# An audio tower on one core: the third norm's centring of chunk 2 joined with the fourth norm's variance of chunk 1, and new orders on every engine

## The chip, the cores and the metric

The kernel runs on one core of a Trainium2 chip. The metric is the device time of one execution in microseconds, the median of three runs. Engines are named as in the profile: PE (TensorE, the products) with PEld (its weight loads), DVE (VectorE), ACT (ScalarE), POOL (GpSimd) and SP (SyncE, which issues the DMAs).

## The reference

Sixty-four sequences of 375 frames with 16 features are cut into patches, and the tokens (64 numbers each, 45 per sequence) go through two layers:

```python
h = _L0_tok_ref(x, ...)                       # patches @ W, layer norm
h = h + _L0_attn_ref(_layernorm(h), ...)      # softmax attention, batch norm, relu, + its input
h = h + _L0_ffn_ref(_layernorm(h), ...)       # one expert of 32 by argmax, 64 -> 16 -> 64
h = h + _L1_attn_ref(_layernorm(h), ...)      # phases: tanh, cos and sin, running sums
h = h + _L1_ffn_ref(_layernorm(h), ...)       # shared net + best 2 of 4 experts

def _layernorm(x, axis=-1, eps=1e-05):
    m = jnp.mean(x, axis=axis, keepdims=True)
    v = jnp.var(x, axis=axis, keepdims=True)
    return (x - m) / jnp.sqrt(v + eps)
```

The batch norm in the first attention takes its mean and variance over all tokens of all sequences, so nothing behind it can start before all of the attention is done.

## The kernel before, in words

A token's 64 numbers lie in the partitions. The 64 sequences are two halves of 32, one in partitions 0 to 63 and one in 64 to 127 (`half[0]`, `half[1]`), and four chunks of 8 sequences along the free dimension, so that a tensor of one chunk is 128 x 360 numbers (CW = 360). There are no loops over time: each of the five engine programs is one list of calls, written out by hand or by a search, such as `variance(3, 1)` (norm 3, chunk 1), and each engine works through its list in order. Engines wait for each other by semaphores.

A layer norm has five steps. `centre(i, src, c)` (lines 342 and 345) multiplies the chunk by a centring matrix into the PSUM tile `cen{i}`; `square(i, c)` (ScalarE, line 937) squares it; `variance(i, c)` (line 368) multiplies the square by a matrix of means into the tile `var{i}`; `log_variance` and `deviation` (ScalarE, lines 943 and 947) make the inverse deviation; and `normalise` (VectorE, line 1385) multiplies it in. The fourth norm's results go on to `gate_logits` (line 607), `shared_first` and `expert_first`.

The matrices of the norms are the same 64 x 64 block for both halves. Where `crosses(i)` holds (norms 3 and 4), the centring is written as two products of 64 x 64, each on a quarter of the array: half h is read and the result goes into half 1 - h. `variance_and_centre(i, a, src, c)` (lines 357 and 359) gives the variance of chunk a and the centring of chunk c of the same norm: four products, one on each quarter, straight for the variance and crossed for the centring. A product of f32 stands as two instructions in the trace.

Every tile of PSUM is in one of eight banks. `psum_plan()` lists for each bank which tiles it holds one after the other; `claim(pe, tile)` waits until the tile before it in its bank has been copied out (`drained`), `arrived` waits for a bank to be filled, `evacuated` for it to be copied out.

The batch norm stands behind `weigh(3)`: VectorE gathers `statistics` of the four chunks and an `aggregate` (line 1436), TensorE averages the halves (`bn_average`, line 445), VectorE and ScalarE make scale and shift in small steps, and `relu` (ScalarE, line 988) releases the first `centre_late` (line 454). ScalarE's `weighed_out(c)` (line 975) copies a chunk of the attention's result. `centre_early` (line 450) adds the first part of the second norm's centring, for which the batch norm isn't needed; `keep_busy` (line 695) multiplies zeros; `router_bias` (line 461) writes the router's bias, a product of the narrower type f32r.

In the experts, `expert_first(c, x)` (lines 647 and 650) fills two tiles, drained by `expert_out` (ScalarE line 1061, VectorE line 1697), `expert_second` (line 661) fills one, drained by ScalarE's `second_out` (line 1068).

## Time and profile before

| | |
|---|---|
| median of 3 runs | 138.04 us (137.99 to 139.95) |
| the profiled execution | 137.98 us |
| its span in the trace | 136.2 us |
| busy: PE, PEld | 131.4 us (96%), 80.8 us (59%) |
| busy: DVE, ACT, POOL | 91.1 us (67%), 84.8 us (62%), 29.8 us (22%) |
| HBM read, written | 4.57 MB, 0.74 MB |

The span is the time from the first to the last instruction of the trace; what lies between it and the execution's time is start and end. Busy time counts a TensorE product from its start to its modelled end, so two products that follow each other closely overlap; the time that one takes in the queue is the distance from its start to the next one's.

### The profile page before, as it was taken

To read this page: it belongs to the slowest core of one execution; us is meant where nothing else is said; L and a number is where in the kernel's file an instruction comes from. 1 tells how busy PE (TensorE), PEld (TensorE's weight loads), DVE (VectorE), ACT (ScalarE), POOL (GpSimd) and SP (SyncE) were. 2 spreads that over 40 slices of the span, in tenths; PEclk is the share of its full clock that TensorE was granted. 3 is DMA by queue.
4 is the path that set the end of the run, shared out by engine and by line. 5 is a ranking of instruction groups with operands and counts; after the bars stand their busy time and mean duration, and the time that the engine had idled before them with its cause. 6 is when DMAs were issued, how large, how long until landed. Compare 5 with 4: busy or idle time off the path is not lost.

```text
span 136.2 us, 3833 instructions
## 1 busy us (share of the span) xinstructions
PE 131.4 (96%) x1514; PEld 80.8 (59%) x1514; DVE 91.1 (67%) x237; ACT 84.8 (62%) x174; POOL 29.8 (22%) x45
## 2 busy tenths in 40 slices
PE   6999999999999999999999999999999999999991
PEld 6644666898555875554665533657654676446550
DVE  0105777999449985545685526899993999857662
ACT  3048886546579534528999058999997788136010
POOL 5000066999915202260000002200000400000000
PEclk9999999999999999999999999999999999999999
DMA  4999000000000000000000000000000000000113
GB/s 124 316 427 442 34 0 5 0 5 5 2 2 0 5 0 5 0 0 0 0 5 0 5 0 7 0 5 0 5 2 5 0 0 5 0 0 2 54 54 108
DMA packets 1601, 5.55 MB, mean 41 GB/s; under 512 B 176, under 2 KB 816, under 8 KB 1456
## 3 DMA queue, kind: packets, MB, share of 16 engines
q1 hardware_dynamic: 1584, 5.31, 10.5%
q8 instruction: 12, 0.20, 0.6%
q14 instruction: 5, 0.04, 0.1%
HBM read 4.57 MB, written 0.74 MB: 39 GB/s over the span
## 4 chain that ended last, share of the span: by engine, by line
PE 88%; DMA 4%; ACT 3%; DVE 1%; SPq 1%; issue 1%
PE psum L515 8%; PE psum L368 8%; PE psum L661 8%; PE psum L647 5%; PE psum L495 5%; PE psum L687 4%; DMA X<-xblk 4%; PE psum L527 3%; PE psum L327 3%; PE psum L402 3%; PE psum L505 3%; PE psum L669 2%; PE psum L680 2%; PE psum L454 2%; PE psum L345 2%; PE psum L624 2%
## 5 line engine op out<-in xcount | busy, mean ns | idle before, releaser
L1068 ACT ACTIVATE e<-psum,W 128x360 f32<-128x360 f32 x16 | 8.5, 558 | 9.1 <-PE psum L661 9.1
L661 PE MATMUL psum<-hid,W 128*64 128x360 f32 x64 | 13.6, 477 | 0.0
L1294 POOL TENSOR_TENSOR xl<-x,xh 128x360 fp32r<-128x360 f32 x4 | 3.5, 886 | 45.4 <-DVE xh L1492 45.1
L368 PE MATMUL psum<-sq,W 128*128 128x360 f32 x32 | 12.7, 487 | 0.2 <-ACT sq L937 0.2
L1515 DVE TENSOR_SCALAR hid<-psum 128x360 f32<-128x360 f32 x17 | 8.6, 528 | 5.9 <-PE psum L505 5.9
L515 PE MATMUL psum<-hid,W 128*64 128x360 f32 x64 | 12.3, 485 | 0.0
L943 ACT ACTIVATE rstd<-psum,eps 128x360 f32<-128x360 f32 x20 | 11.2, 558 | 1.8 <-PE psum L368 1.3
L937 ACT ACTIVATE sq<-psum 128x360 f32<-128x360 f32 x16 | 7.5, 467 | 7.1 <-PE psum L345 4.9
L1705 DVE TENSOR_TENSOR ge<-psum,e 128x360 f32<-128x360 f32 x16 | 7.8, 527 | 6.0 <-PE psum L669 3.6
L1697 DVE TENSOR_SCALAR hid<-psum,W 128x360 f32<-128x360 f32 x21 | 11.6, 583 | 0.4 <-PE psum L650 0.4
L1385 DVE TENSOR_TENSOR x<-psum,rstd 128x360 f32<-128x360 f32 x16 | 8.4, 530 | 4.1 <-ACT rstd L947 3.9
L947 ACT ACTIVATE rstd<-rstd 128x360 f32<-128x360 f32 x20 | 10.0, 503 | 0.4
L1011 ACT ACTIVATE hid<-psum 128x360 f32<-128x360 f32 x15 | 6.6, 472 | 5.7 <-PE psum L505 5.7
L647 PE MATMUL psum<-xh,e1s 64*128 64x360 f32 x64 | 8.8, 352 | 0.0
L495 PE MATMUL psum<-xh,w1s 64*128 64x360 f32 x64 | 8.4, 340 | 0.0
L1281 POOL TENSOR_SCALAR e<-x 128x360 f32<-128x360 f32 x4 | 4.5, 1113 | 16.9 <-DVE x L1385 16.8
L368 PEld LDWEIGHTS psum<-sq,W 128*128 128x128 f32 x32 | 5.4, 188 | 4.3 <-issue 1.9
L687 PE MATMUL psum<-ge,W 128*64 128x360 f32 x32 | 7.8, 472 | 0.0
L1375 DVE SCALAR_TENSOR_TENSOR z<-psum,tokW_centred,rstd 128x360 f32<-128x360 f32 x4 | 2.4, 592 | 7.7 <-ACT rstd L947 7.6
L661 PEld LDWEIGHTS psum<-hid,W 128*64 128x64 f32 x64 | 4.6, 136 | 4.1 <-issue 2.9
L647 PEld LDWEIGHTS psum<-xh,e1s 64*128 64x128 f32 x64 | 5.4, 185 | 2.4 <-issue 2.1
L1288 POOL TENSOR_TENSOR xl<-x,xh 128x360 fp32r<-128x360 f32 x4 | 3.5, 886 | 15.0 <-ACT xh L998 15.0
(212 smaller groups left out, 304.1 us busy)
## 6 DMA issues: line engine op xcount, KB each, us to landing
W<-wpack SPq DMA_DIRECT2D x1, 2410.0 KB, 11.8
X<-xblk SPq DMA_DIRECT2D x4, 368.0 KB, 5.3
out<-X SPq DMA_DIRECT2D x4, 180.0 KB, 1.9
W<-wpack SPq DMA_DIRECT2D x1, 387.0 KB, 6.5
W<-wpack SPq DMA_DIRECT2D x1, 193.5 KB, 2.4
```

The lines of the kernel that those rows point to most:

```text
L368: mm(ps(t), w("mean"), sq[:, c, :], start=True, stop=True).then_inc(full(t), 1)
L495: mm(ps(pair[h]), w1s[half[h], i, m, :], xh[half[h], c, :], start=(i == 0), stop=False)
L515: last = mm(ps(t, half[h]), w("W2", m * D, D), hid[:, c % 2, h * MT + m, :], start=False, stop=(m == MT - 1))
L647: mm(ps(pair[h]), e1s[half[h], i, x * P:(x + 1) * P], x4h[half[h], c, :], start=(i == 0), stop=False)
L661: last = mm(ps(t, half[j]), w("eW2", x * D, D), hid[:, c % 2, h * EX + x, :], start=True, stop=True)
L687: last = mm(ps(t, half[1 - h]), w("eW3", pair * D, D), ge[:, c % 2, i, :], start=False, stop=(pair == 1))
L943: f(rstd[:, c, :], ps(t), ACT.Ln, bias=eps[:, 0:1]).then_inc(free(t), 1)
L947: f(rstd[:, c, :], rstd[:, c, :], ACT.Exp, scale=-0.5).then_inc(rstd_ready[i], 1)
L1068: f(e2[:, c % 2, i, :], ps(t), ACT.Relu, bias=w("eb2", i % 2, 1)).then_inc(free(t), 1)
L1385: tt(by_batch(dst[:, c, 0:CW]) if i > 1 else xa[:, c, :, 0:TOK], by_batch(ps(t)), by_batch(rstd[:, c, :]), ALU.mult).then_inc(free(t), 1)
L1515: ts(hid[:, c % 2, i, :], ps(t), 0.0, None, ALU.max).then_inc(free(t), 1)
L1697: ts(hid[:, c % 2, h * EX + x, :], ps(t), w("eb1", x, 1), 0.0, ALU.add, ALU.max).then_inc(free(t), 1)
```

## The change

`variance_and_centre` gets a second norm number: it now gives the variance of norm i, chunk a, and the centring of norm j, chunk c. The call `variance_and_centre(4, 1, 3, h2, 2)` stands in the place of `centre(3, h2, 2)` and `variance(4, 1)`. The case j = 1 is written, and no call uses it. Beside this the order of calls is new on TensorE, ScalarE, VectorE and GpSimd, calls have changed between ScalarE and VectorE, three of the four idle-time products behind `weigh(3)` are gone, and the bank plan is new throughout. Apart from the joined group and these three, the products are the same.

Three details of the new orders and the new bank plan: GpSimd now casts the router's bias (`router_bs`) before its first `keys_out`. The tile `("pv", 2)` that `weigh(2)` fills stands behind `("pv", 0)` in bank 0, so `weigh(2)` waits for `weighed_out(0)`; before, it stood behind `("v", 2)` in bank 4. And bank 5 holds `("e1", 3, 2, 0), ("s1", 2), ("e2", 3, 0)` one after the other, so `expert_second(3, 0)` waits for ScalarE's `s1_out(2)`.

```diff
-            def variance_and_centre(i, a, src, c):
+            def variance_and_centre(i, a, j, src, c):
 
                 pe.wait_ge(sq_ready[i], a + 1)
-                evacuated(pe, (("moe", c) if i == 3 else ("ret", c)))
-                t, u = (f"var{i}", a), (f"cen{i}", c)
+                if j == 1:
+                    pe.wait_ge(h0_ready[c], 1)
+                else:
+                    evacuated(pe, (("moe", c) if j == 3 else ("ret", c)))
+                t, u = (f"var{i}", a), (f"cen{j}", c)
                 claim(pe, t)
                 claim(pe, u)
...
-            keep_busy(("cen2", 1), 4)
+            router_bias(1)
+            centre_early(0)
+            router_bias(0)
             bn_average()
-            centre_early(0)
             centre_early(1)
             centre_early(2)
             centre_early(3)
+            keep_busy(("var2", 0), 1)
             centre_late(0)
-            router_bias(0)
             centre_late(1)
...
+            variance_and_centre(4, 0, 4, h3, 1)
             routed_out(3, 2)
-            variance_and_centre(4, 0, h3, 1)
-            centre(3, h2, 2)
+            variance_and_centre(4, 1, 3, h2, 2)
             routed_out(3, 3)
-            variance(4, 1)
-            variance_and_centre(3, 2, h2, 3)
             gate_logits(0)
-            variance(3, 3)
+            variance_and_centre(3, 2, 3, h2, 3)
             gate_logits(1)
             shared_first(0)
+            variance(3, 3)
```

ScalarE around the batch norm:

```diff
-            turned_out(1)
+            values_out(1)
             values_out(2)
             values_out(3)
+            turned_out(1)
+            weighed_out(0)
             turned_out(3)
-            weighed_out(0)
             weighed_out(1)
+            weighed_out(2)
             bn_deviation()
-            weighed_out(2)
+            weighed_out(3)
             relu(0)
             relu(1)
-            weighed_out(3)
```

On TensorE behind the attention's last products (`pT,v` are those of `weigh`) the order before has the zeros (L695), the average (L445), four early centrings (L450), and a bias product between the late centrings (L454).

```order
37 L429 MATMUL psum<-pT,v 64x45 x48
38 L695 MATMUL psum<-still 128x128 x4
39 L445 MATMUL psum<-bn,W 128x2
40 L450 MATMUL psum<-h,W 128x360 x4
41 L454 MATMUL psum<-q,W 128x360
42 L461 MATMUL psum<-router_bs,ones 128x192
43 L454 MATMUL psum<-q,W 128x360
44 L368 MATMUL psum<-sq,W 128x360
45 L454 MATMUL psum<-q,W 128x360
```

The same place in the changed kernel, whose lines are numbered four or five higher:

```order
34 L434 MATMUL psum<-pT,v 64x45 x48
35 L466 MATMUL psum<-router_bs,ones 128x192
36 L455 MATMUL psum<-h,W 128x360
37 L466 MATMUL psum<-router_bs,ones 128x192
38 L450 MATMUL psum<-bn,W 128x2
39 L455 MATMUL psum<-h,W 128x360 x3
40 L700 MATMUL psum<-still 128x128
41 L459 MATMUL psum<-q,W 128x360 x2
42 L373 MATMUL psum<-sq,W 128x360 x2
43 L459 MATMUL psum<-q,W 128x360 x2
```

Two bias products and one early centring have moved ahead of the average, and one product of zeros is left, behind the early centrings.

On TensorE around the joined group the order before has `variance_and_centre(4, 0)` in rows 131 and 132, the centring of chunk 2 of the third norm in row 133, and the variance of chunk 1 of the fourth in row 135.

```order
131 L357 MATMUL psum<-sq,W 64x360 x2
132 L359 MATMUL psum<-X,W 64x360 x2
133 L345 MATMUL psum<-X,W 64x360 x2
134 L515 MATMUL psum<-hid,W 64x360 x2
135 L368 MATMUL psum<-sq,W 128x360
136 L357 MATMUL psum<-sq,W 64x360 x2
137 L359 MATMUL psum<-X,W 64x360 x2
138 L607 MATMUL psum<-W,x 64x8 x6
139 L368 MATMUL psum<-sq,W 128x360
140 L607 MATMUL psum<-W,x 64x8 x6
141 L527 MATMUL psum<-x,W 64x360 x4
```

The same place now:

```order
124 L362 MATMUL psum<-sq,W 64x360 x2
125 L364 MATMUL psum<-X,W 64x360 x2
126 L520 MATMUL psum<-hid,W 64x360 x2
127 L362 MATMUL psum<-sq,W 64x360 x2
128 L364 MATMUL psum<-X,W 64x360 x2
129 L520 MATMUL psum<-hid,W 64x360 x2
130 L612 MATMUL psum<-W,x 64x8 x6
131 L362 MATMUL psum<-sq,W 64x360 x2
132 L364 MATMUL psum<-X,W 64x360 x2
133 L612 MATMUL psum<-W,x 64x8 x6
134 L532 MATMUL psum<-x,W 64x360 x4
135 L373 MATMUL psum<-sq,W 128x360
```

Rows 127 and 128 are the joined group; both gate logits (L612) and the second group of the third norm have moved against each other, and the last variance stands behind the shared layer.

On ScalarE in the experts of chunks 2 and 3, before (L1061 drains a first layer, L1068 a second, L1030 and L1035 the shared layer, L1039 is the gates' exponential):

```order
132 L1068 ACTIVATE e<-psum,W 128x360 x2
133 L1030 ACTIVATE z<-psum,W 128x360
134 L1039 ACTIVATE ga<-gl 128x48
135 L1030 ACTIVATE z<-psum,W 128x360
136 L1061 ACTIVATE hid<-psum,W 128x360
137 L1035 ACTIVATE h<-psum,W 128x360 x3
138 L1061 ACTIVATE hid<-psum,W 128x360 x2
```

and now:

```order
125 L1072 ACTIVATE e<-psum,W 128x360 x3
126 L1043 ACTIVATE ga<-gl 128x48
127 L1065 ACTIVATE hid<-psum,W 128x360 x8
128 L1034 ACTIVATE z<-psum,W 128x360
129 L1047 ACTIVATE gs<-gs 128x12
130 L1065 ACTIVATE hid<-psum,W 128x360
131 L1072 ACTIVATE e<-psum,W 128x360
```

ScalarE takes eight drains of first layers in one run, ahead of the shared layer's.

## Rows read from the trace of the kernel before

**Rows 1.** The page, part 1: busy time and share of the span by engine.
```profile
PE 131.4 (96%) x1514; PEld 80.8 (59%) x1514; DVE 91.1 (67%) x237; ACT 84.8 (62%) x174; POOL 29.8 (22%) x45
```

**Rows 2.** The chain of waits: start, length (us), piece of work.
```profile
36.39 0.69 ACT q L988
...
133.37 0.59 DVE X L1710
```

**Rows 3.** The list of waits, TensorE alone: total, times, longest.
```profile
PE psum L454 <- ACT q L988: 0.2, 1, 0.2
```

**Rows 4.** Windows: length, busy PE, PEld, DVE, ACT, POOL, granted clock, DMA.
```profile
102.00:133.40 31.40, 31.33 (x226) 17.80 (x224) 23.09 (x65) 15.90 (x34) 1.77 (x2) 1.00 0.04 13
```

**Rows 5.** The timeline of TensorE from 32.9: start, length, operation, form.
```profile
32.93 1.16 PE L695 MATMUL psum<-still 128*128 128x128 f32 x8
34.05 0.38 PE L445 MATMUL psum<-bn,W 128*128 128x2 f32 x2
...
37.12 0.87 PE L454 MATMUL psum<-q,W 128*128 128x360 f32 x2 [0.17 <-ACT q L988]
37.93 0.35 PE L461 MATMUL psum<-router_bs,ones 64*128 64x192 f32 x1
38.21 0.87 PE L454 MATMUL psum<-q,W 128*128 128x360 f32 x2
38.92 0.77 PE L368 MATMUL psum<-sq,W 128*128 128x360 f32 x2
39.52 0.77 PE L454 MATMUL psum<-q,W 128*128 128x360 f32 x2
...
41.44 0.57 PE L470 MATMUL psum<-W,x 128*64 128x64 f32 x12
```

**Rows 6.** The timeline of VectorE and ScalarE around the batch norm.
```profile
33.73 0.26 DVE L1436 BATCH_NORM_AGGREGATE bn<-stats 128x2 f32<-128x24 f32 x1
...
37.56 0.55 ACT L975 ACTIVATE q<-psum,bvl 128x360 f32<-128x360 f32 x1
...
38.03 0.47 ACT L937 ACTIVATE sq<-psum 128x360 f32<-128x360 f32 x1
```

**Rows 7.** The timeline of TensorE around the joined jobs.
```profile
79.93 0.52 PE L357 MATMUL psum<-sq,W 64*64 64x360 f32 x2
...
80.60 0.77 PE L345 MATMUL psum<-X,W 64*64 64x360 f32 x4
81.30 0.83 PE L515 MATMUL psum<-hid,W 128*64 128x360 f32 x4
82.06 0.87 PE L368 MATMUL psum<-sq,W 128*128 128x360 f32 x2
82.97 0.52 PE L357 MATMUL psum<-sq,W 64*64 64x360 f32 x2
...
83.73 0.52 PE L607 MATMUL psum<-W,x 128*64 128x8 f32 x12
84.47 0.87 PE L368 MATMUL psum<-sq,W 128*128 128x360 f32 x2 [0.22 <-ACT sq L937]
```

**Rows 8.** The timeline of ScalarE in the same stretch.
```profile
80.86 0.47 ACT L937 ACTIVATE sq<-psum 128x360 f32<-128x360 f32 x1 [1.07 <-PE psum L359]
81.23 0.56 ACT L943 ACTIVATE rstd<-psum,eps 128x360 f32<-128x360 f32 x1
81.67 0.47 ACT L937 ACTIVATE sq<-psum 128x360 f32<-128x360 f32 x1
82.02 0.51 ACT L947 ACTIVATE rstd<-rstd 128x360 f32<-128x360 f32 x1
82.97 0.56 ACT L943 ACTIVATE rstd<-psum,eps 128x360 f32<-128x360 f32 x1 [0.43 <-PE psum L368]
```

**Rows 9.** The timeline of TensorE in the experts.
```profile
109.96 0.49 PE L647 MATMUL psum<-xh,e1s 64*128 64x360 f32 x4
...
110.45 0.50 PE L647 MATMUL psum<-xh,e1s 64*128 64x360 f32 x4
```

More of the change, by code:

```diff
@@ L733, in _ @@
             scores(3)
+            turn(0)
             values(1)
-            turn(0)
             values(2)
@@ L840, in _ @@
             expert_first(0, 2)
+            expert_first(0, 3)
+            expert_first(1, 0)
+            expert_second(0, 0)
             encode_first(2)
-            values_pair(1)
-            encode_first(3)
-            encode_second(2)
-            shared_second(0)
-            encode_second(3)
-            expert_first(1, 0)
-            expert_first(1, 1)
-            expert_first(0, 3)
+            encode_first(3)
+            shared_second(0)
+            expert_first(1, 1)
+            encode_second(2)
+            encode_second(3)
+            values_pair(1)
+            expert_second(0, 2)
+            expert_second(0, 1)
+            expert_second(1, 0)
+            expert_second(1, 2)
+            scores_pair(1)
+            shared_second(1)
             expert_first(1, 2)
-            expert_second(0, 0)
-            expert_second(1, 0)
-            expert_second(0, 2)
-            scores_pair(1)
+            retrieve_pair(1)
+            gate_rows(0)
             expert_first(1, 3)
-            shared_second(1)
-            retrieve_pair(1)
-            expert_second(1, 2)
-            expert_second(0, 1)
             centre(4, h3, 2)
-            gate_rows(0)
+            gate_spread(0, 0)
             gate_rows(1)
-            variance_and_centre(4, 2, h3, 3)
-            expert_second(1, 1)
-            gate_spread(0, 0)
+            gate_spread(0, 2)
+            gate_spread(0, 1)
+            variance_and_centre(4, 2, 4, h3, 3)
+            shared_third(0)
+            gate_spread(0, 3)
             variance(4, 3)
@@ L868, in _ @@
             gate_spread(1, 2)
[L869 to L871 removed]
+            gate_spread(1, 1)
+            expert_third(0, 0)
             gate_logits(2)
+            expert_second(1, 1)
+            expert_third(0, 2)
             expert_second(0, 3)
             gate_logits(3)
[L875 removed]
+            expert_second(1, 3)
+            expert_third(0, 1)
+            expert_first(3, 0)
             expert_first(2, 0)
[L877 to L881 removed]
             expert_first(3, 1)
@@ L1121, in _ @@
             deviation(2, 0)
+            log_variance(2, 1)
             square(2, 2)
-            log_variance(2, 1)
             split_hi(0)
@@ L1180, in _ @@
             deviation(4, 1)
+            log_variance(3, 2)
             square(3, 3)
-            log_variance(3, 2)
             deviation(3, 2)
-            log_variance(3, 3)
-            deviation(3, 3)
-            gate_exponent(0)
             s1_out(0)
             s1_out(1)
+            gate_exponent(0)
+            log_variance(3, 3)
+            expert_space(0)
+            expert_out(0, 0, 0)
+            deviation(3, 3)
+            expert_out(0, 1, 0)
+            expert_out(0, 2, 0)
@@ L1340, in _ @@
             remainder(e1s[:, 1], "eW1", slice(0, P), e1s[:, 0])
+            split_lo(2)
+            split_lo(3)
             split4_lo(0)
```

457 lines of the change are left out of this document (221 added, 236 removed), and 55 rows, old and new, of the table held.

## The prediction

> **What bounds the kernel now.** I read the page's busy times first. TensorE is busy 131.4 of 136.2 us [rows 1]; the next engine, VectorE, 67%. The chain of waits is then nearly one line: work of other engines stands on it at the batch norm of the attention (ScalarE's relu at 36.39, line 988) and behind the last product (VectorE's last sum at 133.37, line 1710) [rows 2]. The list of waits gives TensorE one wait of 0.2 us behind that relu, line 454 [rows 3], and there is one more of that size, at 84.47 [rows 7]. The windows say the same: 31.33 of 31.4 us busy from 102 to 133.4, at a granted clock of 1.00, the full 2.4 GHz [rows 4]. A busy share counts a queued product as busy, so I do not use it as a measure of slack; I use the distance from one start to the next. With this the kernel is a queue of TensorE work, and a change pays by (a) taking products out of the queue, (b) filling the one hole that a chain of small steps makes, and loses by (c) making an order in which a product arrives before its input or its bank.
>
> **(a) The joined group.** Before, line 345 centres chunk 2 for the third norm alone: it starts at 80.60 and the next product at 81.30, 0.70 us. Line 368 makes the fourth norm's variance of chunk 1 alone: 82.06 to 82.97, 0.91 us. Both groups of variance_and_centre, lines 357 and 359, which do two such jobs at once on four quarters, start at 79.93 with the next product at 80.60: 0.67 us, and from 82.97 to 83.73: 0.76 us [rows 7]. The second pays for a change of array shape behind it, which I read as 0.10 us: 0.70 for line 345 with a change behind it against 0.60 for the products of line 368 that start at 38.92 and are followed by one of the same shape at 39.52 [rows 5, 7]. So before: one centring and one variance, 0.60 + 0.60; after: one group, 0.60. **Minus 0.60.** The changes of shape in the whole queue go from 94 to 95, counted in the two orders: **plus 0.10**. A wait for several inputs is added: the joined products need the square of the fourth norm's chunk 1 (ScalarE) and h2 of chunk 2 (VectorE), and behind them stand on TensorE routed_out(3, 3) and both chunks' gate logits.
>
> Do they arrive? Call the start of the group of line 357 at 79.93 zero. In the new order one routed_out product pair (0.70) follows it, so the joined group is at 0.77 + 0.70 = 1.47. The square that it needs started at 80.86 and took 0.47 [rows 8]: it ends at 1.40. It just fits. The first gate logits then need the normalised chunk 0: its exponential started at 82.02 behind a square at 81.67 which in the new order stands behind it, so it comes 0.35 to 0.44 sooner [rows 8], about 0.2 after TensorE gets there. The joined group's two results land together, and ScalarE takes log_variance(4, 1) and square(3, 2) one after the other, a logarithm and what follows it 0.44 apart as from 81.23 to 81.67 [rows 8], so the second gate logits wait some 0.2 as well. Before, the same stretch held waits too: 0.91 instead of 0.70 at 82.06, and 0.22 idle before line 368 at 84.47 [rows 7]. New waits 0.4, old ones 0.4 to 0.5: **minus 0.05**, within minus 0.3 and plus 0.4.
>
> What a result needs to reach ScalarE: line 368 starts at 82.06, its products take 0.60, and line 943 starts at 82.97 [rows 7, 8]: 0.31. I use 0.3 for it everywhere.
>
> At this place a rule of the Trainium skill speaks against the change. The page TensorEngine Tiling (Array Packing), section PSUM Bottleneck, says that tiling speeds up the products and not the copying out of PSUM, which may become the bound. By the rows the group puts one turn on ScalarE, 0.44, in front of the second gate logits; the rule taken at its word would put that on the path and leave 0.16 of the 0.60. It is the second rival below, with a price from rows. The same page, section Key Properties, has the array drain when the tiling mode is changed; the trace agrees in kind, at 0.10 a change, and since the counts are 94 and 95 it decides nothing.
>
> **(b) The batch norm.** Before, four idle-time products run from 32.93 to 34.05, and the average of line 445 follows at 34.05, since VectorE's aggregate (33.73, 0.26 long) ends at 33.99. Then the chain of small steps runs until the first centre_late product at 37.12: 3.07 us that no order of TensorE shortens [rows 5, 6]. Four centring products lie in it already. Now two of the router's bias products and one centring product stand ahead of the average, and three centring products and one idle-time product behind it. Ahead: 0.28 + 0.81 + 0.28 = 1.37 where the idle-time products took 1.12 (a bias product is 0.28, from 37.93 to 38.21; a centring one with a bias product behind it 0.81, from 37.12 to 37.93 [rows 5]). The average is 0.25 late, so centre_late(0) goes to 37.37. Dropping three idle-time products is worth nothing in itself: they lie in a hole, and useful products cover it.
>
> What comes back behind it: the square of line 937 started at 38.03, right behind line 975 at 37.56, which is now done before the relu [rows 6]; it starts when its product lands, 37.37 + 0.60 + 0.3 = 38.27, takes 0.47, and the variance after it starts at about 38.77, not at 38.92, since no bias product stands between [rows 5, 6]: 0.15 sooner. From there the chain of variance, logarithm, exponential and product ran in 2.52 us to the router's logits at 41.44, and TensorE had its queue full to that point; now it has less, and the chain sets it: 41.29. After it, between the variances and the next logits, two bias products stand where three were: 0.28 less what the change of shape keeps, 0.2. **Minus 0.35**, with bounds 0 (if the weights of the bias come late from GpSimd, whose router casts now are its first work, or if the average slips more than 0.4) and minus 0.6 (if both bias products are won whole).
>
> **(c) The rest of the new orders.** The number of products is the same elsewhere; only places change. Pair 0 of the second attention comes about 0.9 us sooner against the routed work, which is pushed behind it, and pair 1 later. I followed the two chains by these rows' prices and found TensorE filled at each with 0.1 to 0.8 to spare. But such spare time is what a summation like this gets wrong: the order puts ten more places on a few tenths. I take **plus 0.15** for it; bounds minus 0.8 (from 12 to 33, where softmax steps leave uneven distances, most could be closed) and plus 1.2.
>
> **Sum.** The profiled execution took 137.98 us around its 136.2 span, and the median of the three runs is 138.04. Minus 0.60, plus 0.10, minus 0.05, minus 0.35, plus 0.15 is minus 0.75: a span of 135.45, 137.23 for the profiled execution, **137.2 us** for the median. What follows the last product is unchanged: VectorE's last sum and the last store.
>
> **Rivals.** (1) *Slower: ScalarE's run of drains in the last experts.* The new order hands ScalarE eight drains in a row there, and one after them, of the twelve results of six expert_first calls; before, it had four of the sixteen of this stretch. TensorE makes two results in 0.49 us [rows 9], ScalarE drains one in 0.44 [rows 8]. Eight of them and the drain of the shared layer take 9 x 0.45 = 4.1 us and begin 0.9 after the run does, ending at 5.0; TensorE asks for that bank, with expert_second(3, 0), after six pairs and four more groups of about 0.7 each (0.70 and 0.76 are such groups with a change of shape behind them [rows 7]), 6 x 0.49 + 4 x 0.7 = 5.7. So 0.7 are to spare, if ScalarE comes to the run on time. Ahead of the run it has three drains of second layers and the gates' exponential, which waits for VectorE. If these hold it 2.5 us, TensorE stands 1.8: 137.2 + 1.8 = **139.0**. Slower than before from a delay of 1.5 on. For it: all of the wait is paid, since TensorE is the chain. Against: VectorE is idle enough in that stretch. (2) *No change: the copies and the barrier take it back.* The second gate logits wait the whole square's turn (0.44), and in the attention ScalarE takes weighed_out(0) ahead of turned_out(3), and weigh(2) uses the bank that weighed_out(0) frees, so the last weigh may come 0.3 later and all of the batch norm with it: 137.2 + 0.7 = **137.9**. For it: everything before the barrier is paid in full. (3) *More: the softmax stage.* If the new order there also closes most of its uneven distances, 0.8 more: **136.4**. (4) *The change does not do what it says*: if the joined group's products were to run one after the other, 0.60 more than forecast, 137.8; the rows of the same four quarters (0.67 for four jobs of halves) speak against it, so I fold it into (2).
>
> **How the numbers follow.** Forecast as summed, 136.8 to 137.6: 0.50. Rival 3: 0.15. Rivals 2 and 4: 0.22. Rival 1: 0.13. The range goes from 136.2 (rival 3 with 0.2 of its own) to 138.5 and leaves out most of rival 1 and the tails, under 0.2. A measurement of this kernel can tell about 2% from no change, 2.8 us: 135.3 and 140.8. To be faster than that the order would have to win 2.8 us where the group, the hole and the softmax stage together give 1.8 at their bounds: 0.05. Slower needs rival 1 twice over: 0.04. The same: 0.91.
>
> **What the profile after would show.** Five groups on four quarters instead of four, and the span of line 373 (the old 368) with one product fewer; the joined one at about 0.7 us. The bias products ahead of the average; centre_late(0) 3.1 us behind the average; the first router logits 0.15 us sooner against the end of weigh(3), and the next ones 0.35. TensorE's waits listed at the gate logits, 0.2 each. ScalarE's eight drains with no TensorE wait at expert_second(3, 0). The forecast is wrong if TensorE's busy time falls by 0.6 and idle time of the same size appears, or if the last weigh comes later than before.

## The result and the profile after

The changed kernel takes 140.01 us against 138.35 us for the kernel before in the same comparison: 1.0129 times as long, 95% interval 1.0108 to 1.0150. The forecast was 137.2 with a range to 138.5, so the change costs 1.7 us where 0.8 were to be won; the 1.3% lie inside the 2% within which the forecast called it no change. Four of its fourteen executions ran in a slower state (144.5 to 144.9 us, at a granted clock of 0.964) and are left out of the ratio. Its profiled execution took 140.26 us around a span of 138.5.

Part 1 of the page of the kernel after answers to [rows 1]:

```profile
PE 131.9 (95%) x1510; PEld 79.8 (58%) x1510; DVE 91.5 (66%) x233; ACT 86.9 (63%) x178; POOL 30.1 (22%) x45
```

Four instructions fewer and 0.5 us more of busy TensorE. The list of TensorE's waits after (total, times, longest) answers to [rows 3]; lines have moved, 368 is now 373, 414 is 419, 647 is 652:

```profile
PE psum L419 <- DVE e L1435: 1.3, 2, 0.9
PE psum L704 <- DVE still L1721: 1.1, 1, 1.1
PE psum L329 <- DMA X<-xblk: 0.5, 1, 0.5
PE psum L362 <- DVE X L1529: 0.4, 1, 0.4
PE psum L394 <- POOL e L1289: 0.2, 1, 0.2
```

The first row is new: the turns of the softmax's probabilities (line 419) wait for VectorE, in a stage where the list before had no wait. The second one, 1.1 us at the very start, stands in the list before too. The third one shows something that had to be cleared away first. The input lands a little earlier or later in every execution, and all that follows moves with it: over the seventeen profiled executions of this study the first variance product (line 368 or 373) starts between 8.76 and 10.07 us. The code up to there is the same in all, and from there on kernels with the same orders agree to 0.05 us at each mark up to the place where they part. So I count every profile from that start and call the distance to the end of the span the *counted time*. In all runs below, its distance from the kernel before agrees with the one by the medians' ratio to within 0.3 us. It is 136.2 - 9.36 = 126.84 before and 138.5 - 9.70 = 128.80 after: 1.96 more. Starts of the same TensorE groups, from the timelines (us):

| mark | before | after | after, e1 | after, e14 |
|---|---|---|---|---|
| first variance product | 9.36 | 9.70 | 9.84 | 9.11 |
| values(0) | 24.37 | 25.15 | 25.30 | 24.57 |
| end of weigh(3) | 32.93 | 35.42 | 33.91 | 33.17 |
| router_logits(0) | 41.44 | 43.44 | 42.00 | 41.24 |
| expert_first(0, 0) | 86.50 | 87.85 | 86.47 | 85.67 |
| end of span | 136.2 | 138.5 | 137.0 | 135.3 |

From this the stages, after less before: up to values(0) +0.44; to the end of weigh(3) 10.27 against 8.56, **+1.71**; to router_logits(0) 8.02 against 8.51, **-0.49**; to the first expert 44.41 against 45.06, **-0.65**; from there to the end 50.65 against 49.70, **+0.95**. The gains add up to 1.14, and the three stages that lose to 3.10.

**The large loss.** VectorE and GpSimd after, at the last two probabilities (start, length, operation, form, count):

```profile
29.92 3.12 DVE L1435 TENSOR_TENSOR e<-e,rinv 128x360 f32<-128x360 f32 x2
32.97 0.53 DVE L1440 BATCH_NORM_STATS2 stats<-psum 128x6 f32<-128x360 f32 x1
```

```profile
29.88 2.78 POOL L1276 TENSOR_TENSOR w1s<-W,w1s 32x512 fp32r<-32x512 f32 x2
32.73 1.06 POOL L1283 TENSOR_TENSOR h<-h,x 128x360 f32<-128x360 f32 x1
```

Two probabilities (the softmax's division, `e<-e,rinv`) take 3.12 us, while GpSimd makes two remainders (`w1s<-W,w1s`, what a cast to the narrower type leaves over) in 2.78; the first remainder starts 0.04 us ahead of the first probability. And before, the same instructions:

```profile
29.14 1.38 DVE L1427 TENSOR_TENSOR e<-e,rinv 128x360 f32<-128x360 f32 x2
30.44 0.68 DVE L1395 COPY v<-psum 128x512 f32<-128x512 f32 x1
```

```profile
29.30 0.83 POOL L1261 CAST w1s<-W 128x512 fp32r<-128x512 f32 x1
30.21 1.07 POOL L1275 TENSOR_TENSOR h<-h,x 128x360 f32<-128x360 f32 x1
31.36 1.26 POOL L1268 TENSOR_TENSOR w1s<-W,w1s 32x512 fp32r<-32x512 f32 x1
```

Before, the first of these two remainders starts at 31.36, when VectorE works on results in PSUM. In the new order GpSimd has its router casts behind it early (15.75, in what was idle time) and its third sum too (26.54, before 30.21). Counted from the first variance product it comes to the remainder 1.8 us sooner (20.18 against 22.00), while VectorE comes to the last probabilities 0.4 later (20.22 against 19.78): they now meet. TensorE after, at the turns that wait:

```profile
31.59 0.66 PE L419 MATMUL psum<-W,e 128*128 128x128 f32 x4 [0.46 <-DVE e L1435]
33.10 0.66 PE L419 MATMUL psum<-W,e 128*128 128x128 f32 x4 [0.86 <-DVE e L1435]
33.69 1.81 PE L434 MATMUL psum<-pT,v 45*64 45x45 f32 x96
```

**The gains.** The joined group after (it answers to [rows 7]) is the one at 82.64, and the wait for X stands behind the first gate logits:

```profile
81.88 0.83 PE L520 MATMUL psum<-hid,W 128*64 128x360 f32 x4
82.64 0.52 PE L362 MATMUL psum<-sq,W 64*64 64x360 f32 x2
...
83.40 0.83 PE L520 MATMUL psum<-hid,W 128*64 128x360 f32 x4
84.12 0.52 PE L612 MATMUL psum<-W,x 128*64 128x8 f32 x12
85.07 0.52 PE L362 MATMUL psum<-sq,W 64*64 64x360 f32 x2 [0.43 <-DVE X L1529]
```

0.76 us for the group, change of shape included. Around the batch norm (answer to [rows 5]) the late centring starts 2.58 us behind the average, where it was 3.07:

```profile
36.80 0.39 PE L450 MATMUL psum<-bn,W 128*128 128x2 f32 x2
37.04 2.06 PE L455 MATMUL psum<-h,W 128*128 128x360 f32 x6
38.94 0.38 PE L700 MATMUL psum<-still 128*128 128x128 f32 x2
39.38 0.87 PE L459 MATMUL psum<-q,W 128*128 128x360 f32 x2
```

Between the average and the late centring lie VectorE's small steps. Before, the last two of them run beside a remainder of GpSimd:

```profile
35.37 0.97 POOL L1268 TENSOR_TENSOR b2s<-W,b2s 32x128 fp32r<-32x128 f32 x2
35.51 0.32 DVE L1450 TENSOR_TENSOR bn<-bn,W 128x1 f32<-128x1 f32 x1 [0.56 <-ACT bn L983]
35.86 0.49 DVE L1452 SCALAR_TENSOR_TENSOR bn<-bn,W 128x1 f32<-128x1 f32 x1
```

After, GpSimd is idle from 36.98, and they take half as long:

```profile
38.19 0.16 DVE L1458 TENSOR_TENSOR bn<-bn,W 128x1 f32<-128x1 f32 x1 [0.56 <-ACT bn L987]
38.39 0.22 DVE L1460 SCALAR_TENSOR_TENSOR bn<-bn,W 128x1 f32<-128x1 f32 x1
```

From the average to the relu it is 2.34 us before (34.05 to 36.39) and 1.84 after (36.80 to 38.64).

**The second loss** has no wait at all: TensorE is busy 33.39 of 33.40 us in the window after that answers to [rows 4].

```profile
102.00:135.40 33.40, 33.39 (x287) 19.24 (x279) 22.28 (x63) 19.21 (x41) 1.77 (x2) 1.00 0.04 12
```

### The profile page after: what moved, and what is told of

Same layout as the page of the kernel before. It is cut to its first block, busy times and chain, and to the rows that moved or that the text cites. A ratio compares the mean times of both kernels' runs of the same rounds, so it can differ in the third digit from the quotient of the medians.

```text
span 138.5 us, 3825 instructions
## 1 busy us (share of the span) xinstructions
PE 131.9 (95%) x1510; PEld 79.8 (58%) x1510; DVE 91.5 (66%) x233; ACT 86.9 (63%) x178; POOL 30.1 (22%) x45
## 4 chain that ended last, share of the span: by engine, by line
PE 78%; DVE 8%; DMA 4%; POOL 3%; issue 2%; ACT 1%; SPq 1%; POOLq 0%; DVEq 0%
PE psum L520 8%; PE psum L666 8%; PE psum L373 5%; PE psum L500 5%; PE psum L652 5%; DMA X<-xblk 4%; PE psum L692 4%; PE psum L532 3%; PE psum L329 3%; PE psum L362 3%; PE psum L674 3%; PE psum L510 2%; DVE e L1435 2%; PE psum L685 2%; POOL e L1289 2%
## 5 line engine op out<-in xcount | busy, mean ns | idle before, releaser
L666 PE MATMUL psum<-hid,W 128*64 128x360 f32 x64 | 12.1, 474 | 0.0
L520 PE MATMUL psum<-hid,W 128*64 128x360 f32 x64 | 12.1, 484 | 0.0
L373 PE MATMUL psum<-sq,W 128*128 128x360 f32 x30 | 11.6, 489 | 0.0
L1705 DVE TENSOR_SCALAR hid<-psum,W 128x360 f32<-128x360 f32 x16 | 8.9, 586 | 2.5 <-PE psum L655 2.5
L1065 ACT ACTIVATE hid<-psum,W 128x360 f32<-128x360 f32 x16 | 8.3, 558 | 2.0 <-PE psum L655 2.0
L373 PEld LDWEIGHTS psum<-sq,W 128*128 128x128 f32 x30 | 4.9, 188 | 4.3 <-ACT sq L941 2.4
L692 PE MATMUL psum<-ge,W 128*64 128x360 f32 x32 | 7.2, 471 | 0.0
L500 PEld LDWEIGHTS psum<-xh,w1s 64*128 64x128 f32 x64 | 5.3, 185 | 2.7 <-issue 2.4
```

The source lines that it names most:

```text
L373: mm(ps(t), w("mean"), sq[:, c, :], start=True, stop=True).then_inc(full(t), 1)
L500: mm(ps(pair[h]), w1s[half[h], i, m, :], xh[half[h], c, :], start=(i == 0), stop=False)
L520: last = mm(ps(t, half[h]), w("W2", m * D, D), hid[:, c % 2, h * MT + m, :], start=False, stop=(m == MT - 1))
L666: last = mm(ps(t, half[j]), w("eW2", x * D, D), hid[:, c % 2, h * EX + x, :], start=True, stop=True)
L692: last = mm(ps(t, half[1 - h]), w("eW3", pair * D, D), ge[:, c % 2, i, :], start=False, stop=(pair == 1))
L1705: ts(hid[:, c % 2, h * EX + x, :], ps(t), w("eb1", x, 1), 0.0, ALU.add, ALU.max).then_inc(free(t), 1)
```

## The experiments

Each figure is the median of four to twelve executions, the ratio to the kernel before run beside it with its 95% interval, and the counted time of the one profile. The medians leave 0.2 us open, and more with four or five executions (e4, e5, e8); where less is in question, I go by the counted time.

**GpSimd against VectorE.** *e1*, the changed kernel with one wait:

```diff
             cast(w1_own, "M1")
+            pool.wait_ge(p_ready, 4)
             remainder(w1_own, "M1", lows[0])
```

> The changed kernel with one wait more on GpSimd: its two remainders of w1_own (line 1276, 2.78 us together at 29.88) start only when all four chunks' probabilities are done. Nothing else moves. Theory P (port): in the changed kernel the last two probabilities products on VectorE (line 1435, two inputs in SBUF) took 1.61 and 1.59 us instead of 0.52, because each stood until the GpSimd remainder running beside it had ended. Then here they take 0.52 to 0.6 each, weigh(3) ends about 2.0 us sooner (33.4, not 35.42), some 0.3 comes back in the batch norm since GpSimd is now busy there, and the time falls by 1.5 to 2.1, to 137.9 to 138.5. Theory K (keys): the attention is late because keys_out(1) and (2) on GpSimd stand behind a cast and an add, so that scores(1) and (2) come 0.7 late and everything behind them with it. Then weigh(3) and the time stay within 0.3 of the changed kernel's 140.0, since the keys are untouched.

Measured: 138.78 us, 1.0030 (1.0011 to 1.0048), counted 127.16. One wait on GpSimd gives back 1.64 of the 1.96 us (by the ratios about 1.4); the stage up to the end of weigh(3) gives back 1.66. The expected 137.9 to 138.5 is missed by 0.3: 2.0 us were expected of that stage, and the 0.3 expected around the batch norm did not come. All four probabilities in its profile, grouped by line (busy, mean ns):

```profile
L1436 DVE TENSOR_TENSOR e<-e,rinv 128x360 f32<-128x360 f32 x4 | 2.0, 526 | 0.0
```

The kernel after had 1062 ns there, the kernel before 705. The turns' wait is gone from the list, and weigh(3) ends 8.61 behind values(0), where the kernel before has 8.56.

*e2*, the kernel before with the collision put in:

```diff
             cast(w1_hi, "W1")
+            cast(w1_own, "M1")
             add_h01(1)
-            remainder(w1_lo, "W1", slice(0, P), w1_hi)
-            cast(w1_own, "M1")
-            add_h01(2)
             remainder(w1_own, "M1", lows[0])
             remainder(w1_own, "M1", lows[1])
+            add_h01(2)
+            remainder(w1_lo, "W1", slice(0, P), w1_hi)
```

> The kernel before with only GpSimd's order changed: the cast and the two remainders of w1_own stand ahead of the remainder of w1_lo and of the third add, so that the remainders (2.6 us) run from about 28.6 to 31.3 and not from 31.4 to 34. Theory P (port): they meet the last two probabilities of VectorE (29.14 to 30.52), which end at 31.5 to 31.9; the barrier of the batch norm and the time come 1.0 to 1.3 us later, about 139.4. Theory K (keys): keys_out is untouched, the time stays at 138.0 to 138.4.

Measured: 139.37 us, 1.0064 (1.0039 to 1.0089), counted 127.74, so 0.90 more than before: 1.25 more in the stage up to the end of weigh(3), of which 0.36 come back around the batch norm. Its VectorE and GpSimd:

```profile
28.23 2.97 DVE L1427 TENSOR_TENSOR e<-e,rinv 128x360 f32<-128x360 f32 x2
```

```profile
28.03 2.78 POOL L1268 TENSOR_TENSOR w1s<-W,w1s 32x512 fp32r<-32x512 f32 x2
```

The loss can be put into the kernel before and taken out of the one after, and neither touches TensorE's order. That is the cause of the 1.71 us of this stage, shown from both sides.

*e3*, the kernel before: gates cleared at GpSimd's start, `add_h01(2)` first and `cast(w1_own)` behind a wait for the probabilities, `cast(b2s)` behind one for the batch norm's small steps.

> The kernel before with GpSimd kept from VectorE's way: its zeroing of the gates' tile (1.38 us at 36.40) goes to the start, where GpSimd is idle; the third add stands ahead of the cast of w1_own, and that cast waits for the last probabilities; the casts of b2s wait for the end of the batch norm's small steps. Theory P: the probabilities at 27.28 and 29.58, 0.83 and 0.94 long, lose 0.3 at least of the second, and the batch norm's small steps on VectorE (0.32 and 0.49 at 35.51 and 35.86 against 0.16 and 0.22 in the changed kernel, where GpSimd was idle by then) lose 0.4: 0.4 to 0.8 us faster than before, 137.4 to 137.8. Theory K: no change.

Measured: 138.24 us, 1.0000 (0.9982 to 1.0019), counted 126.76. A miss. Moving `add_h01(2)` ahead of the wait put it in the probabilities' way (mean 776 ns, worse than 705): the attention ends 0.38 later. The small steps did become shorter (0.16 and 0.22), and the stage from weigh(3) to the router's logits went from 8.51 to 8.07, with TensorE's order untouched. So it lost at one place what it won at the other.

*e12* and *e15*, the kernel before with GpSimd kept off both. Both clear the gates at the start and have the second sum behind a wait for two probabilities. e12 has the two remainders of `w1_own` and what follows behind the small steps; e15 has the first of them free, and the second with what follows behind VectorE's affine steps:

```diff
+            pool.wait_ge(p_ready, 2)
             add_h01(1)
+            pool.wait_ge(p_ready, 4)
             add_h01(2)
 ...
-            pool.wait_ge(bn_step, 6)                      (e12)
+            pool.wait_ge(y2_ready, CHUNKS - RELU_ACT)     (e15)
```

> The kernel before with GpSimd kept off VectorE: its second to fourth sums for the residual and the weights' remainders wait for the probabilities, the last remainders for the batch norm's small steps, the gates are cleared at the start. If GpSimd's traffic is what makes two probabilities 829 and 941 ns and the small steps 0.32 and 0.49 us, the probabilities take 525 ns each and the average to the late centring 2.7 us in place of 3.07, and the time is 137.8 to 138.0, the probabilities' part being hidden behind TensorE. If the late remainders hold up the first hidden products, or the durations stay, 138.2 or more.

> The kernel before with GpSimd kept off VectorE: the sums and the first remainders wait for the probabilities, the last ones for the end of the batch norm's affine steps on VectorE (in the run that released them at the small steps' end, an affine step of 464 ns grew to 1403 ns and the late centring waited 0.7 us). The TensorE order is the kernel before's. If GpSimd alone decides that stage, weigh(3) to the router's logits goes from 8.50 to 8.1 us, as with the new order, and 126.84 from the first variance product to 126.4: 137.9 in all. If the new order of the products is needed for the gain, the stage stays at 8.4 to 8.5 and the time at 138.2 to 138.4.

Measured: e12 138.51 us, 1.0013 (0.9992 to 1.0034), counted 127.25; e15 138.18 us, 1.0008 (0.9982 to 1.0033), counted 126.95. In both the four probabilities take 527 ns or less, and weigh(3) ends no sooner than before: in the kernel before their excess was hidden behind TensorE. In e12 the remainders meet the affine steps instead. VectorE there:

```profile
37.45 1.78 DVE L1461 TENSOR_SCALAR q<-q,bn 128x360 f32<-128x360 f32 x2
```

where two of them took 464 and 465 ns each before, and the late centring waits 0.7 us for one. In e15 the stage from weigh(3) to the router's logits is 8.27, a gain of 0.24 without touching TensorE's order (one small step still meets a sum of GpSimd and takes 0.47). It is given back behind it, with a wait of 0.3 us for the router's bias behind GpSimd's casts, which had been pushed back. GpSimd's 30 us of work have to lie somewhere, and each place that is free of VectorE has a deadline behind it.

*e5*, e1 with GpSimd's key tiles back in the kernel before's place, which tests the keys, the rival cause that e1 and e2 were run against:

```diff
             keys_out(0)
-            cast(ident_b[:, :], "ident")
-            add_h01(0)
             keys_out(1)
             keys_out(2)
-            add_h01(1)
             keys_out(3)
+            cast(ident_b[:, :], "ident")
+            add_h01(0)
+            add_h01(1)
```

> The changed kernel with GpSimd waiting for the four probabilities (138.78 us in its run), and in it GpSimd makes the four key tiles ahead of the identity's cast and of the first two sums for the residual, as in the kernel before. If those 0.29 and 0.89 us instructions between the keys hold up the scores, the start of the first values product comes about 0.4 us earlier and the time is 138.3 to 138.5; if the TensorE order of that stage (both middle queries ahead of the second scores) is what costs the 0.4 us, the time stays at 138.7 to 138.9.

Measured: 139.43 us, 1.0086 (1.0055 to 1.0117), counted 128.05. values(0) starts 15.42 behind the first variance product, e1 has 15.46: the place of the keys is not what costs 0.44 there. A hole of 0.2 us ahead of the third scores, the last row of TensorE's waits after, is about half of it; with the keys moved it is still 0.18 wide. The time is 0.9 *worse*, by the known mechanism, since the sums now stand beside the probabilities (mean 888 ns). What makes the hole and the rest of the 0.44 was not parted further; all of it lies ahead of values(0), where the first norms, queries and scores have a new order.

**The joined group.** *e7*, e1 with the group taken apart where it stands:

```diff
-            variance_and_centre(4, 1, 3, h2, 2)
+            variance(4, 1)
+            centre(3, h2, 2)
```

> The same kernel with GpSimd's wait (138.78 us), and the joined group taken apart where it stands: the variance of the second chunk's fourth norm, then the centring of the third chunk's third norm, as two groups. By the prediction's term for the joined group this costs 0.6 to 0.7 us, so 139.4 to 139.5. If the products that stand behind it wait for other engines anyway (the gate's logits wait 0.2 us for X in the changed kernel), only 0.4 us or less of it is seen, 139.2 or less.

Measured: 139.35 us, 1.0086 (1.0054 to 1.0117), counted 127.93 against 127.16. The group is worth 0.77 us here; 0.74 of it lies between the router's logits and the first expert.

*e4*, the kernel before with the group and the changed kernel's local order around it, e.g. on TensorE:

```diff
+            variance_and_centre(4, 0, 4, h3, 1)
             routed_out(3, 2)
-            variance_and_centre(4, 0, h3, 1)
-            centre(3, h2, 2)
+            variance_and_centre(4, 1, 3, h2, 2)
             routed_out(3, 3)
-            variance(4, 1)
-            variance_and_centre(3, 2, h2, 3)
             gate_logits(0)
-            variance(3, 3)
+            variance_and_centre(3, 2, 3, h2, 3)
             gate_logits(1)
             shared_first(0)
+            variance(3, 3)
```

> The kernel before with the joined group alone: variance_and_centre(4, 1, 3, h2, 2) with the changed kernel's order of the ten calls around it on TensorE, ScalarE and VectorE, everything else and the bank plan as before. My term for the joined group (0.60 of products, 0.05 of waits) says 0.5 to 0.7 us faster than before, 137.5 to 137.8. The rival, that the copies out of PSUM or the later chain take it back, says 0.2 or less.

Measured: 140.21 us, 1.0131 (1.0104 to 1.0157), counted 128.91. The same edit loses 2.07 here. TensorE's waits in that stretch of e4, 78 to 92 us:

```profile
PE psum L357 <- ACT rstd L942: 0.5, 1, 0.5
PE psum L647 <- DVE x L1384: 0.5, 1, 0.5
PE psum L527 <- ACT rstd L942: 0.4, 1, 0.4
PE psum L357 <- DVE X L1520: 0.3, 1, 0.3
```

The first is a bank: in the kernel before's plan var4 of chunks 0 and 1 share one, and the joined group has to wait for the first one's logarithm. The changed plan gives each its own. The next two are banks as well, not late expert drains as the expectation of e11 has it: `("e1", 0, 2, 1)` stands behind `("cen3", 3)`, which the last normalisation empties (88.93 us), and `("s1", 0)` behind `("var3", 2)`, which a logarithm empties. Of the 2.07 us, 0.74 lie ahead of the first expert and 1.33 behind it.

*e11*, e4 with both mended: `("var4", 1)` in a bank of its own, `variance(3, 3)` ahead of `shared_first(0)`, ScalarE's order to match.

> The kernel before with the joined group, as in the run that took 140.21 us, with two things mended that its trace shows: the variance of the joined group has a bank of its own (it shared one with the first half's variance and waited 0.5 us for its drain), and the variance of the third norm's last chunk goes ahead of the shared expert's first products, with ScalarE's order to match, so that the experts' drains on VectorE don't stand behind a late normalisation (0.5 and 0.4 us of waits). If the prediction's 0.60 us for the joined group holds in these surroundings, 137.6 to 137.9. If the chain from the squares to the gate's logits sets that stretch and the group saves nothing, 138.2 to 138.6.

Measured: 139.01 us, 1.0051 (1.0026 to 1.0075), counted 127.41. Mending wins 1.50, but the group still loses 0.57 against the kernel before, 0.31 of it ahead of the first expert. Both expected ranges are missed. Its waits in the stretch:

```profile
PE psum L368 <- ACT sq L936: 0.5, 1, 0.5
PE psum L357 <- DVE X L1520: 0.4, 1, 0.4
PE psum L357 <- ACT sq L936: 0.2, 1, 0.2
```

The chain of square, logarithm and normalised input is now what TensorE waits for. The changed kernel has one more routed_out group (0.76) left to place there, since it kept it back from the stretch ahead of `retrieve_pair(0)`: four behind it, where the kernel before has three. The group is worth 0.77 in the changed kernel and less than nothing in the kernel before. That the missing cover makes the difference is my reading; no run moved that group alone.

**The batch norm's order.** *e8*, e1 with TensorE's order around the batch norm as before (four filler products ahead of the average, the bias products behind); *e10* the same with the filler in another bank:

```diff
-            router_bias(1)
-            centre_early(0)
-            router_bias(0)
+            keep_busy(("cen2", 0), 4)        (e8: ("cen2", 1))
             bn_average()
+            centre_early(0)
 ...
-            keep_busy(("var2", 0), 1)
             centre_late(0)
+            router_bias(0)
+            router_bias(1)
```

> The same kernel with GpSimd's wait (138.78 us), and around the batch norm the kernel before's TensorE order: four filler products ahead of the average, the router's bias products behind the first late centring, no filler product behind the early ones. By the prediction's term this costs 0.35 us, so 139.1 to 139.2. If the chain of small steps from the average to the late centring sets the time of that stage and not the products in it, 138.7 to 138.9.

> The changed kernel with GpSimd's wait (138.78 us), with the kernel before's TensorE order around the batch norm, as in the run that took 139.77 us, but with the four filler products in a bank that is free at that time, where that run waited 0.9 us for a drain of ScalarE. By the prediction's term for the batch norm the order costs 0.35 us: 139.1 to 139.2. If the gain of that stage lies in VectorE's small steps (0.16 and 0.22 us where the kernel before has 0.32 and 0.49), which no GpSimd instruction meets any more, and not in the order of the products, 138.7 to 138.9.

Measured: e8 139.77 us, 1.0113 (1.0068 to 1.0157), counted 128.28; e10 138.68 us, 1.0031 (1.0009 to 1.0053), counted 127.53. In e8 the filler itself waited for a bank: `PE psum L700 <- ACT q L979: 0.9`; it tells nothing else. e10 has no such wait: 0.37 more in counted time, 0.30 of it before the router's logits (32.46 against 32.16 behind the first variance product). Its ratio is e1's, which can't tell 0.3 us. But e10 does not have the kernel before's order whole: a second bias product stands in the stretch (37.99 to 38.38 for two, where one takes 0.28), and two variances stand behind one another (39.10 to 40.53 for the two, where one takes 0.60).

e3 is the better test: it has the kernel before's order whole, undisturbed small steps, and a stage of 8.07 us, where the changed kernel has 8.02. Its first late centring starts 3.86 us behind the end of weigh(3), which is sooner than in the changed kernel (3.96; before 4.19); from there to the logits it takes 4.21, the changed kernel 4.06. So of the 0.49 us that the stage won, 0.44 come from GpSimd being out of VectorE's way, and 0.05 are left for TensorE's order.

**The tail.** The changed kernel's two last results are finished back to back (2 x 0.59 us), and I took the second for a loss. *e6* puts `expert_third(3, 1)`, `(3, 3)` ahead of `(2, 3)` and finishes and stores chunk 3 first; *e9* puts them ahead of `(2, 1)`, `(2, 3)`, so that each pair stays on both halves of the columns.

> The same kernel with GpSimd's wait (138.78 us), and the last products turned: the fourth chunk's two remaining expert products go ahead of the third chunk's last one, its result is finished and stored first, the third chunk's last. In the changed kernel both results are finished back to back after the last product (1.20 us). If that second step of 0.6 us is the tail's whole loss, 138.1 to 138.3; if the last product or its gated input sets the end whatever the order, 138.7 to 138.9.

> The changed kernel with GpSimd's wait (138.78 us), and the fourth chunk's last two expert products ahead of the third chunk's last two, each pair still side by side on the two halves of the columns; the fourth chunk's result is finished and stored first. The run before this one that turned the tail put two products of the same half behind each other, and the time from its last group of products to the end grew from 5.53 to 6.05 us. If the halves are what cost it, that time falls to 5.0 us or less and the run takes 138.2 us; if the last gated tile sets the end whatever the order, it stays at 5.5 and the run at 138.7 to 138.9.

Measured: e6 139.04 us, 1.0054 (1.0023 to 1.0086), counted 127.63; e9 138.37 us, 1.0004 (0.9981 to 1.0027), counted 127.17. e9's counted time is e1's, 127.16; its lower median is what ten runs leave open. My reading was wrong. The chain that ended last in the changed kernel (start, length, piece):

```profile
133.99 0.99 PE psum L692 x6
134.99 0.03 issue
135.01 0.59 DVE X L1718
135.60 0.01 issue
135.62 0.59 DVE X L1718
```

The last product of all ends at 135.58, and the second sum begins 0.04 behind it. Nothing is lost; from the last product's end to the end of the span it is 2.9 us before (133.33 to 136.2) and 2.9 after. e6 was the useful miss: it set two products on the same half behind each other, and the first sum came 2.64 us behind the start of the last group of products, where e1 has 2.10.

**Products alone on a half.** That led to the second loss. `expert_third(c, i)` is one product of 128 rows by 64 columns, on one half of the array's columns; i = 0 and 1 go to one half, 2 and 3 to the other. It stands as two instructions in the timeline, and the expectations below call each of these a product. In the changed kernel one stands alone at 112.57 and its partner at 117.82:

```profile
112.57 0.77 PE L692 MATMUL psum<-ge,W 128*64 128x360 f32 x2
113.27 0.60 PE L652 MATMUL psum<-xh,e1s 64*128 64x360 f32 x4
...
117.82 0.82 PE L692 MATMUL psum<-ge,W 128*64 128x360 f32 x2
118.57 0.43 PE L682 MATMUL psum<-route,b3s 128*128 128x360 f32 x1
```

Each takes 0.70 and 0.75 us from start to start, a change of shape included. Two products on both halves, four instructions, take 0.60 together. *e13* moves `expert_third(0, 1)` down to `expert_third(0, 3)`; *e14* also `expert_third(0, 0)` to `expert_third(0, 2)`:

```diff
-            expert_third(0, 0)                (e14)
             gate_logits(2)
             expert_second(1, 1)
+            expert_third(0, 0)                (e14)
             expert_third(0, 2)
 ...
-            expert_third(0, 1)
 ...
             gate_spread(1, 3)
+            expert_third(0, 1)
             expert_third(0, 3)
```

> The changed kernel with GpSimd's wait (138.78 us; 127.16 us from the first variance product to the end), with one expert product moved: expert_third(0, 1) goes down to stand ahead of expert_third(0, 3), its partner on the other half of the columns. Alone they take 0.70 and 0.75 us, four such products side by side 0.60. If products that stand alone on a half are what makes the experts' stretch 0.83 us longer than before, this pair wins back 0.7 to 0.8: 126.4 from the first variance product, 138.0 to 138.2 in all. If their time is set by something else (changes of shape, inputs), no more than 0.2 comes back.

> As the kernel before this one in the call, and expert_third(0, 0) goes down past the gate's logits and one expert_second to its partner expert_third(0, 2) too. If halves left alone are the cause, another 0.2 to 0.4 us comes back: 126.1 from the first variance product, 137.7 to 138.0 in all, faster than both kernels. If the products of both kinds already overlapped there, nothing more comes back than in the run before.

Measured: e13 138.09 us, 0.9984 (0.9963 to 1.0005), counted 126.53, so 0.63 less than e1; e14 **137.35 us, 0.9949 (0.9927 to 0.9971)**, counted 126.19. e14 is faster than both kernels (the kernel before beside it took 138.13). The pair in e13, and the other one in e14:

```profile
115.68 0.83 PE L692 MATMUL psum<-ge,W 128*64 128x360 f32 x4
```

```profile
107.23 0.81 PE L666 MATMUL psum<-hid,W 128*64 128x360 f32 x4
107.87 0.78 PE L692 MATMUL psum<-ge,W 128*64 128x360 f32 x4
```

The 0.83 us of e1's experts stretch (50.53 against 49.70) are gone: it is 49.63 in e14. That keeping partners together wins 0.90 there is shown. That such products are all of the difference from the kernel before is not, since that one has a product alone too, and no run paired it:

```profile
126.98 0.82 PE L687 MATMUL psum<-ge,W 128*64 128x360 f32 x2
```

## Why the prediction was wrong, by its own steps

- **What bounds the kernel.** Right for the kernel before: TensorE's queue, 88% of the chain that ended last. After it is 78%, with 8% on VectorE and 3% on GpSimd. The prediction read [rows 3] as a list without danger. In the trace before, the four probabilities have a mean of 705 ns, where undisturbed ones take 525 (e1), and this was not asked why.
- **(a) The joined group**, -0.55 with its change of shape and waits. Right in sign and somewhat small: 0.77 counted (e7), at 0.76 us for the group. Its wait on `routed_out` and the square did fit; the wait of 0.43 us that came is on X, which the step had not as a term. What it left unsaid is that the gain hangs on the banks and on the surroundings (e4, e11: the same edit costs 2.07 and 0.57 in the kernel before).
- **(b) The batch norm**, -0.35. The stage won 0.49, but that the number is near is luck. The prediction had it from TensorE's order, and called the small steps a chain of 3.07 us "that no order of TensorE shortens". It was 2.58 after: GpSimd's remainder no longer fell on it, and that alone is worth 0.44 (e3), which the prediction had at nothing. TensorE's order is worth some 0.05 in this stage by e3, at most 0.3 by e10; its 0.2 for the bias products behind the first logits was not parted.
- **(c) The rest of the new orders**, +0.15, bounds to +1.2. **This is the step that failed**: the three stages that lost, all of them of this term, add up to 3.10. Of that, 1.64 is GpSimd in VectorE's way (e1, e2), about 0.8 expert products alone on a half (e13, e14), 0.44 the early orders, not parted; some 0.2 is left without a name. The step followed two chains by the prices of undisturbed rows. It gave GpSimd's new order no term, though the diff moves the router casts and sums there, and so it had no wait of TensorE on a probability that GpSimd holds up.
- **The rivals.** Rival 1, ScalarE's run of drains: no TensorE wait on it in the list after. Rival 2, copies and barrier: the last weigh did come later, by the probabilities and not by a copy or a bank (with GpSimd waiting the stage takes 8.61, before 8.56), and the copies out of PSUM did not take the group's gain back (0.77 in e7). Rival 3, the softmax stage closing its gaps: it went the other way. Rival 4: the group did run side by side.
- **What would show it wrong**: "if the last weigh comes later than before". It did, by 1.71 in its stage.

The Trainium skill states the rule on the page SBUF — State Buffer, section Who interferes with whom: a VectorE instruction with two inputs in SBUF contends with a GpSimd instruction that reads SBUF, for a port pair that they share and that is locked, not divided. The traces agree in kind: 3.12 us for two probabilities while 2.78 us of remainders run, and 0.53 for an instruction of VectorE that reads PSUM under GpSimd's sum at 32.73. Taken at its word, the rule has each probability wait for the rest of its remainder, about 1.3 and 1.2 us; each took 1.08 more than 525 ns, some 0.2 less than that. Of these 2.15 us the counted time felt 1.64. The Trainium skill's page TensorEngine Tiling (Array Packing), section Key Properties, says that different tiles can run at the same time. The trace agrees: two half-width products on both halves take 0.60 us, and one alone takes 0.70 with its change of shape. This speaks for keeping partners together.

## What to carry to other kernels

A move on an idle engine is priced by what it will run beside: list what VectorE does with two SBUF inputs at each new place of a GpSimd instruction, since a collision is paid by whoever waits for VectorE. A wait on GpSimd can be cheap (e1), but work that it pushes back meets the next deadline (e12, e15). When an order is changed, count products that lose their partner on the other half of the array, because one alone costs as much as the two together and no wait shows it. When two products are joined, look up the banks of both results and what empties them. Count profiles from the arrival of the input, and an edit worth 0.3 us can be read stage by stage from one execution, where the median of ten can't tell it.

## What the runs showed that was not expected

- Two 525 ns instructions of VectorE took 3.12 us beside two of GpSimd; GpSimd's own grew little, from a mean of 1262 ns before to 1350.
- The affine step on VectorE, tensor_scalar from SBUF to SBUF, grew from 464 to 1403 ns beside a remainder (e12).
- One product on one half of the columns takes 0.75 us with a change of shape behind it (117.82 to 118.57 after), two on both halves 0.76 (115.68 to 116.44 in e13).
- The batch norm's small steps of 128x1 numbers took 0.32 and 0.49 us beside a remainder of GpSimd, 0.16 and 0.22 without one.
- The input's arrival moves the whole of an execution by up to 1.3 us (8.76 to 10.07), at a mean granted clock of 0.997 to 1.00.
